# Cross-attention and ternary feed-forward: weights loaded by head group, and a split output projection

## The diff under test

Wq, Wk and Wv come as one block for each head group, all on the queue of SyncE, with what the first slot needs in front; the query projection of slot 0 is made before the keys and values. Wo and the attention output are each split into a high and a low fp32r half, and the output projection is twelve fp32r products. The 8-bit rows are cast by ScalarE and stored unturned; the load of a tile in the feed-forward part turns them by DMA. The last tile is handled on its own: all its gate and up products come before the down products of tile 29, and its hidden rows are turned by TensorE. Some small set-up tables are made on VectorE, the residual of a slot comes later on GpSimd, and buffers are placed anew over ones that are dead by then.

```diff
             def load_tile(t, four):
-                sp.dma_start(xq_b[:, four], xq_d[t.value].rearrange("p (c n) -> p c n", c=KC))\
+                sp.dma_start_transpose(xq_b[:, four], xq_d[t.value])\
                     .then_inc(xq_b_in[four], 16)
...
             for n in range(4):
                 load_x(n)
+            load_wq(0)
             load_ctx(0)
-            sp.dma_start(wk_sb[:], wk.rearrange("(c p) n -> p c n", p=P)).then_inc(wk_in, 16)
+            load_wk(0)
+            load_wv(0)
...
+            load_wk(1)
+            load_wv(1)
+            load_wq(1)
...
             load_x(4)
             load_x(5)
-            sp.dma_start(wo_sb[:], wo.rearrange("(c p) n -> p c n", p=P)).then_inc(wo_in, 16)
+            load_wq(2)
+            load_wk(2)
+            load_wv(2)
             load_x(6)
             load_ctx(1)
+            load_x(7)
+            load_wq(3)
+            load_wk(3)
+            load_wv(3)
             for n in range(4):
                 load_abs(n)
-            load_x(7)
...
@@ GpSimd @@
+            def low_att(s):
+                b, m = s // G, s % G
+                pool.wait_ge(att_hi_out, s + 1)
...
+                nc.gpsimd.tensor_tensor(att_lo[:, b % 2, m, :], rden[:], att_hi[:, b % 2, m, :].bitcast(F32),
+                                        ALU.subtract).then_inc(att_lo_out, 1)
...
             def slot(s):
+                spread_max(s)
+                if 1 <= s < 5:
+                    low_wo(s - 1)
+                if 5 <= s < 31:
+                    rstd2_of(s - 5)
                 if s >= 4:
                     residual(s - 4)
-                spread_max(s)
-                if 5 <= s < 31:
-                    rstd2_of(s - 5)
...
+                if s > 0:
+                    low_att(s - 1)
...
@@ TensorE @@
-            def turn_xq(t, where=DEN):
-                pe.wait_ge(zr_out, t + 1)
-                halves = z[:, t % 4, :].bitcast(F16)
-                for c in range(KC):
-                    mm_ = nc.tensor.transpose(where[:, c * 64:(c + 1) * 64].bitcast(F16),
-                                              halves[:, 2 * c * P:2 * (c + 1) * P:2], ident16[:])
-                mm_.then_inc(xq_turned, 1)
...
+            O_PARTS = tuple((a, w, m) for a, w in ((att_hi, wo_hi), (att_hi, wo_lo), (att_lo, wo_hi)) for m in range(G))
...
-                    pe.wait_ge(att_out, b * G + G)
-                for m in chunks:
-                    mm_ = nc.tensor.matmul(where[:], att_t[:, b % 2, m, j * P:(j + 1) * P], wo_sb[:, m, :],
-                                           start=(m == 0), stop=(m == G - 1))
-                if G - 1 in chunks:
+                for k in range(first, last):
+                    a_part, w_part, m = O_PARTS[k]
...
+                    mm_ = nc.tensor.matmul(where[:], a_part[:, b % 2, m, j * P:(j + 1) * P], w_part[:, m, :],
+                                           start=(k == 0), stop=(k == len(O_PARTS) - 1))
...
-                    project_o(s - 5 if s < 31 else 27, OX, (0, 1, 2))
+                    project_o(s - 5 if s < 31 else 27, OX, 0, 10)
                 turn_max(s)
                 if s >= 5:
-                    project_o(s - 5 if s < 31 else 27, OX, (3,))
+                    project_o(s - 5 if s < 31 else 27, OX, 10)
...
-                if s >= 7:
-                    pe.wait_ge(den_step, (s - 1) * 3 + 1)
-                    turn_xq(s - 7)
...
+                if peeled == NS - 2:
+                    for u in range(FU):
+                        gate_up(t + 1, u, nxt)
                 for u in range(FU):
-                    if peeled != NS - 1:
+                    if peeled is None or peeled < NS - 2:
                         gate_up(t + 1, u, nxt)
+                    if peeled == NS - 1 and u == 2:
+                        turn_last(0, PJ)
+                        turn_last(1, OX)
                     if peeled != 0:
                         down(t - 1, u, (t.c + 3) % 4, (t.c + 1) % 2)
...
@@ ScalarE @@
+                nc.scalar.activation(att_hi[:, b % 2, m, :], rden[:], ACT.Identity).then_inc(att_hi_out, 1)
...
+                nc.scalar.activation(xq[:, t % 2, :], z[:, t % 4, :], ACT.Identity, bias=consts[:, 2:3]).then_inc(xq_out, 1)
...
@@ VectorE, attention_out @@
-                nc.vector.tensor_tensor(att_t[:, b % 2, m, :], PV[:], rden[:], ALU.mult).then_inc(att_out, 1)
+                dve.wait_ge(den_step, s * 4 + 3)
+                nc.vector.tensor_tensor(rden[:], PV[:], rden[:], ALU.mult).then_inc(den_step, 1)
```

More of the change, by code:

```diff
@@ L148, in build @@
         region_w = cursor[0]
[L149 to L152, removed]
+        wq_hi = sb("wq_hi", [P, G, KC, P], F32R)
+        wq_lo = sb("wq_lo", [P, G, KC, P], F32R)
+        wk_sb = sb("wk_sb", [P, G, KC, P])
+        wv_sb = sb("wv_sb", [P, G, KC, P])
         xn_hi = [sb("xn_hi0", [P, KC, S], F32R)]
@@ L179, in build @@
         rden = sb("rden", [P, S])
-        att_t = sb("att_t", [P, 2, G, S])
-        wq_sb = att_t[:, 1]
+        region_a, half_a = cursor[0], 4 * G * S
+        att_hi = sb("att_hi", [P, 2, G, S], F32R)
+        att_lo = sb("att_lo", [P, 2, G, S], F32R)
+        neg_in, _ = place("neg_in", [P, B, SK], I32, region_a)
+        wq_sb, _ = place("wq_sb", [P, G, KC * P], F32, region_a + half_a)
+        wo_sb, _ = place("wo_sb", [P, KC, D], F32, region_a + 3 * half_a)
+        hid_q, at = place("hid_q", [P, 2, F], BF16, region_a)
+        assert at <= region_a + half_a
+        gate, at = place("gate", [P, 2, 512], F32, region_a + 2 * half_a)
+        y_out, at = place("y_out", [P, 2, D], F32, at)
+        assert at <= region_a + 3 * half_a
         x1 = sb("x1", [P, 4, X1W])
@@ L254, in sem @@
             return stack.enter_context(nc.semaphore(name))
-        mask_in, bias_in, bvo_in = sem("mask_in"), sem("bias_in"), sem("bvo_in")
-        wq_in, wk_in, wv_in, wo_in = sem("wq_in"), sem("wk_in"), sem("wv_in"), sem("wo_in")
+        mask_in, bias_in, bv_in, bo_in = sem("mask_in"), sem("bias_in"), sem("bv_in"), sem("bo_in")
+        wo_in = sem("wo_in")
+        wq_in = [sem(f"wq_in{m}") for m in range(G)]
+        wk_in = [sem(f"wk_in{m}") for m in range(G)]
+        wv_in = [sem(f"wv_in{m}") for m in range(G)]
         x_loaded = [sem(f"x_loaded{k}") for k in range(4)]
@@ L286, in build @@
             sem("v_out"), sem("part_out"), sem("m_out"), sem("m_hi_out"), sem("m_lo_out"))
-        den_step, att_out, x1_out, ln2_step, z_step = (
-            sem("den_step"), sem("att_out"), sem("x1_out"), sem("ln2_step"), sem("z_step"))
-        setup_dve, pick_out, w_step = sem("setup_dve"), sem("pick_out"), sem("w_step")
+        den_step, x1_out, ln2_step, z_step = sem("den_step"), sem("x1_out"), sem("ln2_step"), sem("z_step")
+        wo_hi_out, wo_lo_out, att_hi_out, att_lo_out = (
+            sem("wo_hi_out"), sem("wo_lo_out"), sem("att_hi_out"), sem("att_lo_out"))
+        setup_dve, pick_out, mask_out, w_step = sem("setup_dve"), sem("pick_out"), sem("mask_out"), sem("w_step")
+        last_turned = sem("last_turned")
+        last_rounded = [sem(f"last_rounded{half}") for half in range(2)]
+        last_evac = [sem(f"last_evac{half}") for half in range(2)]
         hid_out, hid_max, h_step, y_out_s = sem("hid_out"), sem("hid_max"), sem("h_step"), sem("y_out_s")
@@ L405, in slot @@
                 if s == 31:
+                    sp.wait_ge(scores, NS)
                     for k in range(4):
@@ L456, in step @@
                     load_tile(t + 2, (t.c + 2) % 4)
-                for half in range(2):
-                    turn_hid(t, half, t.c % 4, t.c % 2)
+                if t.a or t.c < NS - 1:
+                    for half in range(2):
+                        turn_hid(t, half, t.c % 4, t.c % 2)
                 if not t.a and t.c == 0:
@@ L534, in _ @@
             nc.gpsimd.memset(mask_rows[:, :, SK:P].bitcast(F32), 2 * NEG).then_inc(setup_pool, 1)
[L535 to L554, removed]
+            assert IDENT_DONE + 6 == POOL_SETUP
+            rstd1_of(0)
+            rstd1_of(1)
             pool.wait_ge(bias_in, 32)
             nc.gpsimd.tensor_scalar(bq_sb[:], bq_sb[:], DH ** -0.5, 0.0, ALU.mult, ALU.add).then_inc(setup_pool, 1)
-            assert done + 2 == POOL_SETUP
+            rstd1_of(2)
+            rstd1_of(3)
             for n in (4, 5, 6):
@@ L587, in _ @@
             steps_of(Lin(0), 0)
+            low_att(NS - 1)
             residual(29)
@@ L620, in project_kv @@
                     mm_ = nc.tensor.matmul(where[0:SK, 256:256 + P], ctx_sb[:, b % 2, c, :],
-                                           wv_sb[:, c, m * P:(m + 1) * P], start=(c == 0), stop=(c == KC - 1))
+                                           wv_sb[:, m, c, :], start=(c == 0), stop=(c == KC - 1))
                 mm_.then_inc(kv_proj, 1)
@@ L626, in project_q @@
                 b, m = s // G, s % G
-                pe.wait_ge(xn_lo_out, b * TT + TT)
+                if s < G:
+                    pe.wait_ge(wq_hi_out, m + 1)
```

(138 more changed lines are left out.)

140 lines of the change are left out of this document (67 added, 73 removed).

## What the kernel has to compute

```python
B, S, D, H, F, SK = 8, 512, 512, 16, 2048, 120
# x: (8, 512, 512), ctx: (8, 120, 512), mask: (8, 120), all weights fp32
xn = layernorm(x)
q = heads(xn @ Wq + bq) / sqrt(32)
k, v = heads(ctx @ Wk + bk), heads(ctx @ Wv + bv)
scores = where(mask == 0, -1e20, q @ k.T)
x = x + merge(softmax(scores) @ v) @ Wo + bo
# bitlinear: activations rounded to 8 bits by row, weights to -1, 0, 1 times their mean
h = layernorm(x)
x = x + bitlinear(silu(bitlinear(h, w_gate)) * bitlinear(h, w_up), w_down)
```

## Baseline

| what | value |
|---|---|
| time, median of 3 runs | 794.01 us (793.54 to 794.76) |
| the profiled execution's own time | 793.23 us |
| its span in the trace | 791.2 us |
| TensorE busy (PE) | 750.9 us, 95% |
| VectorE, ScalarE, GpSimd busy | 576.6, 493.2, 200.7 us |
| 0 to 15 us: PE busy, granted clock, DMA share | 3.65 us, 1.00, 0.85 |
| 15 to 30 us: the same | 10.19 us, 0.66, 0.99 |
| 200 to 300 us (attention): PE, VectorE, ScalarE, GpSimd busy | 100.00, 85.70, 63.33, 48.48 us |
| 400 to 440 us (between the parts): PE busy | 36.45 us |
| 440 to 740 us (feed-forward): PE, VectorE, ScalarE busy | 295.50, 199.59, 205.08 us |

### Profiler output for the unedited kernel

The page is one execution under the profiler, slowest core; times in us unless marked ns, Lnnn a source line. Parts: engine busy times, 40 slices in busy tenths (PEclk is TensorE's granted clock), DMA queues, the critical chain, the costliest instruction groups (busy, mean ns, idle before and its releaser), DMA issues.

```text
span 791.2 us, 12993 instructions
## 1 busy us (share of the span) xinstructions
PE 750.9 (95%) x4130; PEld 394.8 (50%) x4130; DVE 576.6 (73%) x1226; ACT 493.2 (62%) x675; POOL 200.7 (25%) x319
## 2 busy tenths in 40 slices
PE   3699989999999999999998889999999999999996
PEld 2566546556565655656552334444444444444442
DVE  5479868888888888887866656667667666666672
ACT  2388536666666666656564576666666666766763
POOL 5434535454544545432314200000000000000000
PEclk9799999999999999999999989999999999999999
DMA  9677224353544445345368144454444444544543
GB/s 322 231 248 290 103 68 136 123 156 131 160 124 149 140 133 166 108 133 206 122 213 286 52 115 116 111 121 111 107 109 107 116 119 119 119 114 111 114 103 83
DMA packets 115958, 112.68 MB, mean 142 GB/s; under 512 B 73039, under 2 KB 82255, under 8 KB 115911
## 3 DMA queue, kind: packets, MB, share of 16 engines
q1 hardware_dynamic: 114144, 108.98, 46.6%
q10 hardware_dynamic: 1767, 3.10, 1.1%
HBM read 68.00 MB, written 27.28 MB: 120 GB/s over the span
## 4 chain that ended last, share of the span: by engine, by line
PE 88%; DVE 5%; DMA 2%; ACT 2%; POOL 1%; issue 1%; SPq 0%; ACTq 0%
PE bank L792 14%; PE bank L778 13%; PE bank L780 13%; PE bank L702 12%; PE bank L630 11%; PE bank L617 4%; PE bank L644 4%; PE bank L620 4%; PE bank L676 3%; PE bank L683 3%; DVE part L1087 3%; PE bank L610 2%; DMA x_in<-in_x 2%; PE bank L665 2%; PE bank L648 1%
## 5 line engine op out<-in xcount | busy, mean ns | idle before, releaser
L778 PE MATMUL bank<-w_tern,xq_b 128*128 128x512 bf16 x512 | 196.1, 383 | 0.0
L780 PE MATMUL bank<-w_tern,xq_b 128*128 128x512 bf16 x512 | 195.9, 383 | 0.0
L1225 DVE TENSOR_TENSOR hid<-bank,gate 128x512 f32<-128x512 f32 x128 | 88.1, 688 | 103.4 <-ACT gate L966 103.4
L966 ACT ACTIVATE gate<-bank,s_gu 128x512 f32<-128x512 f32 x128 | 86.8, 678 | 99.7 <-PE bank L780 99.6
L792 PE MATMUL bank<-w_tern,hid_t 128*128 128x512 bf16 x512 | 131.9, 383 | 4.4 <-DMA hid_t<-hid_q 4.4
L702 PE MATMUL bank<-wo_sb,att_t 128*128 128x512 f32 x256 | 120.9, 603 | 1.1 <-DVE att_t L1121 1.1
L879 ACT ACTIVATE probs<-bank 128x512 f32<-128x512 f32 x128 | 66.1, 603 | 83.6 <-PE bank L665 83.6
L1228 DVE TENSOR_REDUCE hmax<-hid 128x1 f32<-128x512 f32 x128 | 87.8, 686 | 4.4
L1087 DVE TRANSPOSE_TENSOR_REDUCE part<-bank 128x16 f32<-128x512 f32 x128 | 80.3, 684 | 8.0 <-PE bank L648 8.0
L792 PEld LDWEIGHTS bank<-w_tern,hid_t 128*128 128x128 bf16 x512 | 50.5, 99 | 66.5 <-DMA hid_t<-hid_q 4.9
L584 POOL TENSOR_TENSOR s_gu<-x_b,w_mean 128x2 f32<-128x2 f32 x32 | 6.2, 195 | 305.1 <-DMA x_b<-x_d 305.1
(11 more groups left out here) (103 smaller groups left out, 1105.3 us busy)
## 6 DMA issues: line engine op xcount, KB each, us to landing
w_abs<-in_w_all SPq DMA_DIRECT2D x24, 512.0 KB, 4.7
w_raw<-in_w_all SPq DMA_DIRECT2D x24, 512.0 KB, 5.0
x_d<-x SPq DMA_DIRECT2D x32, 256.5 KB, 2.8
x_b<-x_d SPq DMA_DIRECT2D x32, 256.5 KB, 2.9
x_in<-in_x SPq DMA_DIRECT2D x32, 256.0 KB, 3.4
x_res<-in_x SPq DMA_DIRECT2D x32, 256.0 KB, 3.4
out_y<-y_out SPq DMA_DIRECT2D x32, 256.0 KB, 2.0
w_d<-w_t SPq DMA_DIRECT2D x24, 256.0 KB, 5.2
```

Source lines behind the costliest of these rows:

```text
L778: nc.tensor.matmul(gates[:], xq_b[:, four, c, :], w_tern[:, unit_place(u), c, :], start=(c == 0), stop=(c == KC - 1))
L780: mm_ = nc.tensor.matmul(ups[:], xq_b[:, four, c, :], w_tern[:, unit_place(FU + u), c, :], start=(c == 0), stop=(c == KC - 1))
L966: nc.scalar.activation(gate[:, u % 2, :], (where or GB[u % 2])[:], ACT.Silu, scale=s_gu[:, four, 0:1])\
L1225: nc.vector.tensor_tensor(hid[:, two, cols], (where or UB[u % 2])[:], gate[:, u % 2, :], ALU.mult)\
```

## Forecast, written ahead of the run

TensorE was taken to set the attention slots, their gain capped by VectorE's loop of about 12.0 us; 794 - 15 (slots) - 8 (start) - 3 (between the parts) - 5 (end) = 763 us, range 751 to 774 us.

## On the chip

Faster: a run takes 3.6% less time than it did.

The changed kernel takes 765.43 us (median of 4 runs, 763.96 to 767.04) where the kernel before takes 794.17 us beside it: a ratio of 0.9639, with a 95% interval of 0.9612 to 0.9666. That is 28.7 us less. The profiled execution of the changed kernel took 766.77 us with a span of 765.0 us.

A forecast was written before the change was run, and what follows sets the result against it.

The forecast's parts named there:

- TensorE's relief in a slot: Attention slots: fp32r products for fp32 passes and four transposes gone, some 0.85 us less TensorE work per slot.
- The cap by VectorE: Attention slots: VectorE's loop with the scores needs about 12.0 us, so a slot loses only about 0.6 us.
- The number of slots: Attention part, sixth slot to last: 27 slots get the gain and lose 15 us together.
- The start: Before the first scores: quarter matrices in front and query projection first bring them from 32.38 to about 24 us, 8 us less.
- Between the parts: Between attention and feed-forward: four projections and the last transposes save about 3 us.
- The end: Last down products: no wait for a DMA transpose, and standing behind other TensorE work, about 5 us less.
- The way to a slower kernel: Feed-forward tiles: transposing loads delay each hidden transpose by 2 us, giving about 819 us; slower put at 0.04.

## Review

### Why the prediction was right

It said 763 us, range 751 to 774; measured were 765.43 us. The main cause is as it was told: in the attention part TensorE sets the order of the slots, and 23 slots lost 0.77 us each, 17.8 us in all, because TensorE got less to do. With the fp32 output projection put back alone the slot went from 11.80 to 12.25 us and the kernel to 778.44 us; with the transposes of the quantised rows put back as well it was 12.57 us, the length of before, and the kernel took 783.63 us. So the split of the output projection is 0.45 us of a slot, and the transposes taken from TensorE are 0.32 us. What the forecast had wrong is what stops the gain in a slot, and the size of its terms for the start and for the stretch between the parts; these errors partly cancel, so that the sum came so close is in part luck.

Point by point:

- **TensorE's relief in a slot.** Forecast: 0.45 us by twelve fp32r products for eight fp32 passes, and 0.40 us by the transposes, 0.85 us together. Measured: 0.45 and 0.32 us. The step was right. That its first term came out to the hundredth is luck: it went by the busy times of single products (0.46 and 0.27 us), which overlap; their starts lie 0.43 and 0.23 us apart, which makes 0.68 us, and TensorE loses the rest again in the changed slot, about 0.1 us of it by waiting for VectorE's maxima. The second term was 0.08 us too large: the 0.40 us was a busy time of four pipelined transposes, and in the trace of before the next product began 0.24 us after the first of them. The Trainium skill says in "Trainium Kernel Development and Optimization", section "Performance Expectations", that matmul busy time is a bad metric for how close a kernel is to roofline, because matmuls are pipelined. This case agrees on a smaller scale, for the cost of one group of products, with 0.40 us busy and 0.32 us of slot.
- **The cap by VectorE.** Forecast: VectorE's loop from the maxima over the low half of q and the scores to the next maxima needs 12.0 us, so a slot loses only 0.6 us, 15 us in 27 slots. This was the step that failed: VectorE's loop does not set the slot of the changed kernel. Its two parts, 10.93 us and about 1.3 us, add up to 12.2 us, and the forecast went by 12.0 without saying what it left out. The 10.93 us between the maxima and the end of the low half of q held half a microsecond of pauses, 0.25 us of them marked in the trace as a wait for TensorE, which went when TensorE got faster (10.43 us after). With only four products in the projection, VectorE's loop showed its own length, 11.70 us. TensorE's order of work reached 11.80 us first: with VectorE's busy time in the slot cut from 10.59 to 10.15 us the slot stayed at 11.79 us. The cap is real, but 0.1 us below where the slot ended.
- **The number of slots.** Forecast 27, measured 23. Slots 5 to 7 took 42.54 us against 42.60: slot 5 is longer, and in slot 7 TensorE waits 2.6 us for the mean of the weights, with or without the change, and in the profiles of both kernels the clock fell behind that wait (0.90 and 0.80 on average in the slot). Slot 31 belongs to the stretch between the parts.
- **The start.** Forecast: first scores at 24 us in place of 32.38, which stood behind whole weight matrices. They began at 21.65 us, and the first maxima came 9.8 us earlier; with all blocks of Wq, Wk and Wv loaded in front this was 6.8 us, so the order of the blocks is 3.0 us, and the rest was not taken apart. In the trace of before, a wait for Wk (2.70 us) is only one of the two longest between TensorE's first transposes and the first scores; the other, of 2.53 us, is for an x tile. Then 5.1 us of the gain were given back in slots 0 to 4. The forecast took the added copies and subtractions to fit into the idle time of ScalarE and GpSimd. That holds from slot 8 on and failed in slots 1 to 4, where a slot had 9.3 us and the chain now runs over ScalarE's copies, GpSimd's subtractions, its normalisation and its spread of the maxima. Moving one of these subtractions out of the way shortened slots 2 to 4 by 0.2 us each, of 0.95 us; the rest was read from the chain and not removed. Slot 0 lost 2.5 us by a wait of 1.76 us for a normalised x tile and by a query projection that took 3.94 us in place of 2.75, at a mean clock of 0.69. The net of the start is 4.7 us, not 8.
- **Between the parts.** Forecast 3 us less, measured 0.4 us more. TensorE has less to do there, but the chain in this stretch goes over VectorE, ScalarE and at its start GpSimd. With a third of the projection's products the stretch took 63.29 us, against 63.26, and with less VectorE work 60.48 us: as it stands, TensorE's work does not set it. (With the fp32 product put back it took 65.44 us in one profile and 63.72 us in another.) One wait that the forecast did not have comes from the change itself, which put the residual behind the spread of the maxima on GpSimd. In slot 31 VectorE now waits 2.45 us for it, where it did not wait before; first the changed kernel, then the kernel before:

```profile
397.46 0.69 DVE L1195 TENSOR_TENSOR x<-bank,x_res 128x512 f32<-128x512 f32 x1 [2.45 <-POOL x_res L534]
```

```profile
417.66 0.69 DVE L1129 TENSOR_TENSOR x<-bank,x_res 128x512 f32<-128x512 f32 x1
```

This wait lies on the chain, and 2.45 of the 3.4 us that are missing would be explained by it; no run took it away.

- **The end.** Forecast 5 us less, measured 4.0 us. The wait for the DMA transpose of the last hidden rows (4.4 us) is gone, and the last down products follow others at the full clock (1.00 on average, 0.68 before).
- **The way to a slower kernel.** The transposing loads did not hold up the hidden transposes. Such a load landed after 2.7 us (2.2 us as a plain one), the hidden rows after 3.2 us (3.1 before), and 28 feed-forward tiles took 290.08 us in both kernels.

Stage by stage the forecast came to 31 us and the spans of the two profiled executions differ by 26.2 us: the larger gain in the slots (2.8 us) partly cancelled the smaller ones at the start, between the parts and at the end (7.7 us). The medians differ by 28.7 us, which leaves the sum 2.4 us off.

### What to carry to other kernels

A floor for an engine's loop must be taken without the waits inside it: a wait for the engine that is about to become faster goes with it. When the limiting engine and the next one come within 0.1 us of each other, more relief of the first brings next to nothing, and in the one run that tried it, it even cost time by the clock. Work that fits into idle engines in a long stage can still lie on the chain in a short one, so look at the first slots by themselves.

### What the runs showed of the hardware

Taking work from TensorE made the kernel slower, in the one run made of it. With 4 products in place of 12 TensorE waited 1.56 us at one place of each slot, its granted clock fell to 0.50 (1.2 of 2.4 GHz) in five of 22 slots, and each such slot took 13.2 us in place of 11.7; the kernel took 769.46 us, over the 763.96 to 767.04 us of the four runs with all products. The other 17 slots took 11.5 to 11.7 us with the same wait and a clock of 1.00, and why it fell in some and not in others the runs do not show. The Trainium skill says in "TensorE: Matmul & The Clock Gate", section "What's actually happening", that the default state is throttled and activity releases the throttle. The trace agrees: 0.50 right behind a stretch with 0.17 us of work in 1.50 us, and 1.00 again later in the same slot.

A transposing load of a tile took 1.2 us of SyncE's issue time, where the plain load took 0.33 us; they landed after 2.7 and 2.2 us. The feed-forward tiles, bound by TensorE, did not feel it.
